# Transposing the experts' gathered rows with DMA transfers in place of TensorE and VectorE

### Which function is being tuned?

```python
def _L0_ffn_ref(x, gate_w, expert_w):
    scores = jnp.einsum('bsh,eh->bse', x, gate_w)
    chosen = jnp.argmax(scores, axis=-1)
    onehot = jax.nn.one_hot(chosen, gate_w.shape[0], dtype=x.dtype)
    expert_out = jnp.einsum('bsh,efh->bsef', x, expert_w)
    return x + jnp.einsum('bsef,bse->bsf', expert_out, onehot)

x = L0_attn_x                      # (2, 8192, 1024) float32, 8 experts
xn = _layernorm(x, axis=-1)
s = _L0_attn_ref(xn, ...)          # 16 heads, 2 KV heads, window of 256
g = _silu(_L0_ffn_ref(xn, L0_ffn_gate_w, L0_ffn_expert_w))
x = x + s * g
```

### Which lines change?

The chunk's transposes on TensorE and the copy on VectorE go. SyncE issues one transposing transfer per chunk, from the gathered rows to `xT`. `xT` has three buffers instead of two, and the gathered rows four instead of five. The loads of the x tiles move from SyncE's queue to ScalarE's, four after each silu of chunks 15 to 18. The first output projections wait for VectorE's last attention output where they waited for the last copies.

```diff
-NXR = 5
+NXR = 4
...
-        xT = [QX[:, b * 1024:(b + 1) * 1024] for b in range(2)]
-        xr = [QX[:, 2048 + b * 1024:3072 + b * 1024] for b in range(3)] + [X[:, b * 1024:(b + 1) * 1024] for b in range(2)]
+        xT = [QX[:, b * 1024:(b + 1) * 1024] for b in range(2)] + [X[:, 1024:2048]]
+        xr = [QX[:, 2048 + b * 1024:3072 + b * 1024] for b in range(3)] + [X[:, 0:1024]]
...
-            def load_xt(t):
-                E.dma_start(out=x_t[t], in_=x_halo[128 + t * 128:256 + t * 128, :]).then_inc(s_xt[t], 16)
...
-            for t in range(NT):
-                if t % 4 == 0:
-                    E.wait_ge(s_z, 16 + t // 4)
-                load_xt(t)
+            def ffn_transpose(c):
+                E.wait_ge(s_xr[c % NXR], 16 * (c // NXR + 1))
+                if c == 0:
+                    E.wait_ge(s_q, 4 * NT)
+                if c >= 3:
+                    E.wait_ge(s_z, c - 2)
+                E.dma_start_transpose(out=xT[c % 3].rearrange("p (c q) -> p c q", c=HB),
+                                      in_=xr[c % NXR]).then_inc(s_xT[c % 3], 16)
+
+            for c in range(NS):
+                ffn_transpose(c)
...
-            def ffn_transposes(c):
-                n = piece["f", c]
-                E.wait_ge(s_xr[c % NXR], 16 * (c // NXR + 1))
-                E.wait_ge(*copied(n - 2))
-                for hb in range(HB):
-                    ins = E.transpose(psT[:, bank(n) + hb * 128:bank(n) + (hb + 1) * 128],
-                                      xr[c % NXR][:, hb * 128:(hb + 1) * 128], id_bf)
-                ins.then_inc(s_tr, 1)
...
-                E.wait_ge(*copied(piece["f", c]))
+                E.wait_ge(s_xT[c % 3], 16 * (c // 3 + 1))
...
-                        ins = E.matmul(z[:, half * 512:half * 512 + 512], xT[c % 2][:, hb * 128:(hb + 1) * 128], w,
+                        ins = E.matmul(z[:, half * 512:half * 512 + 512], xT[c % 3][:, hb * 128:(hb + 1) * 128], w,
...
-                    E.wait_ge(*copied(piece["f", NS - 2]))
-                    E.wait_ge(*copied(piece["f", NS - 1]))
+                    E.wait_ge(s_oev, 2 * NW)
...
-            ffn_transposes(0)
...
-                    ffn_transposes(c + 1)
...
-            def ffn_in(c):
-                n = piece["f", c]
-                E.wait_ge(s_tr, n + 1)
-                if c >= 2:
-                    E.wait_ge(s_z, c - 1)
-                E.tensor_copy(out=xT[c % 2], in_=psT[:, bank(n):bank(n) + 1024]).then_inc(s_tb[n % 2], 1)
...
-            ffn_in(0)
             for c in range(NS):
-                if c + 1 < NS:
-                    ffn_in(c + 1)
                 ffn_add(c)
...
             for c in range(NS):
                 ffn_silu(c)
+                if 15 <= c < 19:
+                    E.wait_ge(s_z, c + 1)
+                    for t in range(4 * (c - 15), 4 * (c - 14)):
+                        E.dma_start(out=x_t[t], in_=x_halo[128 + t * 128:256 + t * 128, :]).then_inc(s_xt[t], 16)
```

More of the change, by code:

```diff
@@ L181, in build_program @@
         s_xr = [sem(f"s_xr{i}") for i in range(NXR)]
+        s_xT = [sem(f"s_xT{i}") for i in range(3)]
         s_z = sem("s_z")
@@ L206, in build_program @@
                 piece["p", u - 1, i - 1] = len(piece)
-        for c in range(NS):
-            piece["f", c] = len(piece)
         def wq_half(h, r):
```

### Where does the old version spend its time?

How to read it: one execution, slowest core, us unless ns; L and a number is a source line. 1 busy time by engine, 2 the same in 40 slices (tenths; PEclk the granted TensorE clock), 3 DMA queues, 4 the chain that set the end, 5 groups by cost and what they waited for, 6 DMA issues and landing times.

```text
span 492.3 us, 11700 instructions; the slowest of 8 cores (477.4 to 492.3 us)
## 1 busy us (share of the span) xinstructions
PE 361.9 (74%) x3994; PEld 244.9 (50%) x3994; DVE 296.4 (60%) x496; ACT 221.7 (45%) x453; POOL 180.8 (37%) x133
## 2 busy tenths in 40 slices
PE   0005696888888778887777855799999879999930
PEld 0004575667676667676665634455555334444410
DVE  2302266687777787777786686344444332199993
ACT  0203378777787887788886644032222112000000
POOL 2000444054541345443244202156664202166664
PEclk9999889899998999999999966799999899999985
DMA  8960009849497694959868193448965999794433
GB/s 223 291 180 6 23 24 147 155 99 175 99 180 140 126 203 94 164 128 157 167 103 137 23 153 81 133 131 181 205 181 106 204 248 332 223 360 164 162 137 128
DMA packets 47111, 75.94 MB, mean 154 GB/s; under 512 B 22096, under 2 KB 22224, under 8 KB 47056
## 3 DMA queue, kind: packets, MB, share of 16 engines
q0 software_dynamic: 15296, 31.48, 36.3%
q1 hardware_dynamic: 27056, 30.94, 23.4%
q10 hardware_dynamic: 4704, 12.78, 7.0%
HBM read 71.80 MB, written 18.61 MB: 184 GB/s over the span
## 4 chain that ended last, share of the span: by engine, by line
PE 38%; issue 18%; DMA 17%; DVE 16%; ACT 6%; DVEq 2%; POOL 1%; POOLq 1%; ACTq 0%; SPq 0%
PE psA L512 11%; PE psB L403 11%; DMA edge<-edge_r 7%; DMA g_d<-PP,QX 7%; PE psP L434 4%; DVE nmx L608 3%; DVE W L746 3%; ACT QX L828 3%; DVE QX L599 3%; PE psA L417 2%; DVE OT L625 2%; PE psB L386 2%; PE psB L456 2%; PE psB L383 2%; PE psP L487 2%
## 5 line engine op out<-in xcount | busy, mean ns | idle before, releaser
L850 ACT ACTIVATE PP<-psA,nmx 128x288 bf16<-128x288 f32 x256 | 114.4, 503 | 46.0 <-DVE nmx L608 42.4
L608 DVE TENSOR_REDUCE nmx<-psA 128x2 f32<-128x576 f32 x128 | 95.9, 753 | 44.9 <-PE psA L422 43.7
L289 POOL TENSOR_SCALAR QX<-X,stats,rstd 128x1024 bf16<-128x1024 f32 x14 | 52.9, 3779 | 124.5 <-PE psP L434 95.9
L512 PE MATMUL psA<-W,QX 128*128 x368 | 87.0, 392 | 0.5 <-DVE QX L730 0.5
L403 PE MATMUL psB<-QX,W 128*128 128x128 bf16 x1024 | 70.4, 224 | 8.0 <-DVE QX L599 5.2
L403 PEld LDWEIGHTS psB<-QX,W 128*128 128x128 bf16 x1024 | 61.6, 100 | 9.9 <-issue 9.9
L860 ACT COPY PP<-psP 128x768 bf16<-128x768 bf16 x64 | 51.1, 799 | 19.6 <-PE psP L434 18.7
L434 PE MATMUL psP<-c_bf,PP 128*128 128x128 bf16 x576 | 51.4, 229 | 9.5 <-ACT QX L828 7.9
L512 PEld LDWEIGHTS psA<-W,QX 128*128 128x128 bf16 x368 | 36.2, 101 | 41.8 <-issue 5.8
L456 PE MATMUL psB<-KV,PP 128*128 128x65 bf16 x384 | 34.8, 198 | 23.9 <-DVE OT L625 19.8
L417 PE MATMUL psA<-KV,QX 64*128 64x288 bf16 x256 | 39.0, 301 | 14.8 <-ACT PP L850 14.6
(11 more groups left out here) (106 smaller groups left out, 503.5 us busy)
## 6 DMA issues: line engine op xcount, KB each, us to landing
W<-expert_t POOLq DMA_DIRECT2D x8, 2048.0 KB, 20.7
W<-x_halo SPq DMA_DIRECT2D x20, 512.0 KB, 24.1
y<-W ACTq DMA_DIRECT2D x16, 512.0 KB, 2.7
X<-x_halo SPq DMA_DIRECT2D x14, 512.0 KB, 8.4
W<-wq ACTq DMA_DIRECT2D x4, 1024.0 KB, 29.1
xn_d<-QX SPq DMA_DIRECT2D x16, 256.0 KB, 6.4
W<-g_d SPq DMA_DIRECT2D x16, 256.0 KB, 8.5
PP<-wo POOLq DMA_DIRECT2D x8, 256.0 KB
```

What stands on the lines that cost most here:

```text
L289: E.tensor_scalar(out=xnbf[ch % 2], in0=x_ch[ch], scalar1=stats2[:, (ch % 2) * 2:(ch % 2) * 2 + 1], scalar2=rstd[:, ch % 2:ch % 2 + 1], op ...
L512: ins = E.matmul(z[:, half * 512:half * 512 + 512], xT[c % 2][:, hb * 128:(hb + 1) * 128], w, start=(hb == 0), stop=(hb == HB - 1))
L608: E.reduce_max(nmx[:, (k % 4) * 2:(k % 4) * 2 + 2], psA[:, at:at + 1024].rearrange("p (a b) -> p a b", a=2)[:, :, 0:288], axis=AX, negate= ...
L850: ins = E.activation(out=P[w % 2][:, g * 1152 + i * 288:g * 1152 + (i + 1) * 288], in_=psA[:, at + g * 512:at + g * 512 + 288], func=AF.Ex ...
```

### How fast was the old version?

| what | value |
|---|---|
| median of 3 runs | 491.23 us |
| the profiled execution: time | 494.16 us |
| the profiled execution: span of the slowest core | 492.3 us |
| TensorE matmul busy, share of the span | 361.9 us, 74% |
| VectorE busy | 296.4 us, 60% |
| ScalarE busy | 221.7 us, 45% |
| GpSimd busy | 180.8 us, 37% |
| expert matmuls (L512), 368 of them | 87.0 us |
| transposes of gathered rows (L487), 184 of them | 15.0 us |
| copies of the transposed rows (L730), 23 of them | 15.7 us |

### What did the forecast say?

It took TensorE to bound the early expert chunks, then transfers, with scatters of 11 us from 380.00. Terms -4 (TensorE) + 5 (start) + 3 and + 4 (DMA load) gave +8: 499 us, between 485 and 516.

### Did it help?

The kernel now needs 8.9% more time.

The changed kernel took 536.0 us (median of 4 runs, 533.61 to 543.42) against 491.38 us before in the same comparison (4 runs). The ratio is 1.0891, with a 95% interval from 1.0829 to 1.0953: 44.6 us slower by the medians. Executions that count as slow stay out of the ratios, as here the one of 543.42 us; the profiled execution with the x loads held back, further down, is another (537.13 us).

The account below looks back on a forecast made before the run.

Parts of the forecast that it names:

- The transfer's price: Expert stage: each 256 KB transfer, at 192 GB/s of a stage 0.92 busy, takes an estimated 1.25 us of all DMA engines.
- Half of it shows: Expert stage: half the transfers' DMA time lengthens six weight-load chunks, 3 us, and the last seven chunks, 4 us.
- the 0.59 early: Early expert stage before the change: the DMA engines' busy share, against 0.92 during output weight loads and 0.99 during x loads.
- The later start: First expert matmul: transfers queue on SyncE behind the last head transpose, so it starts near 318.5, 5 us late.
- TensorE's saving: Sixteen chunks before the scatter chain: 0.45 us less TensorE each, at most 7 us, counted as 4 with four row buffers.
- The rival: Expert stage: transfers fit gaps, scatters take 8 instead of 11 us; gives 483 us; faster by over 0.2% had chance 0.24.

### Why was the prediction wrong?

The prediction was 499 us, slower by 8, between 485 and 516. The direction was right, the size was not: 536.0 us, 44.6 us slower.

**The main cause** is the load that the 23 transposing transfers put on the 16 DMA engines in a stage whose gathers, weight loads, scatters and x loads need the same engines. On core 3 one transfer of 256 KB took 2.18 us of all engines, and over the first 16 chunks the engines' share rose from 0.64 of 64 us to 0.94 of 80 us, with the rate hardly changed (159 and 166 GB/s). Four runs divide the 8.9%. With four row buffers and the moved x loads but TensorE's transposes kept, the kernel took 500.4 us (ratio 1.0106). With transposing transfers added to that which no engine waits for, 516.8 us (1.0452): load alone, 16 us. With the whole chain in place but a copy of 32 KB where each transfer stood, 507.1 us (1.0279). With ordinary copies of the full 256 KB, 519.1 us (1.0486). With the transposing ones, 536.0 us (1.0891). So of the 8.9%, about 1% is the buffer and the x loads, another 2% the longer chain with hardly any load on it, 2% the bytes, and 4%, 17 us by the medians and 20 by the ratios, the transposing form of those bytes. The division is between runs, and each ratio is uncertain by 0.6 to 1 per cent. It also depends on what waits: load that nothing waits for costs 3.5 of the 9, and taking nearly all load off the finished change gives 6 back. The 2.7 between are paid only where the chain waits for transfers among that load. Whether the 4% of the form is all load is not shown: even at its quickest a transposing transfer landed later than the ordinary copy (3.0 us after its issue against 2.2). The likeliest rival, a loop of row buffers too short for the longer chain, falls: with the fifth buffer given back the kernel took 534.5 us, no change that can be measured.

**The transfer's price was right for a transfer alone, and mis-sized for one among traffic.** The prediction took 256 KB at the rate of a busy stage, an estimated 1.25 us of all engines. Where only transposing transfers ran, on core 3 of the changed kernel from 318 to 320 us, this is what one took: 1645 packets in 98.0% of 2 us, 19 ns of one engine each, so 1.26 us for the 1056 packets of a transfer.

```profile
q1 hardware_dynamic: 1645, 0.40, 98.0%
```

That the two agree is luck, for the rate used is one of gathers and weight loads, in packets of some 2.7 KB (2831 for 7.60 MB from 330 to 370 us of the kernel before), and the transposing transfer goes in packets of about 250 bytes. Among the gathers, weight loads and scatters from 320 to 400 us a packet of it took 33 ns and the transfer 2.18 us; an ordinary copy of the same bytes in its place took 0.70. The Trainium skill ("Advanced Engine Details and Errata", X-Bar Transpose) says that transposing DMAs are as fast as regular ones on this chip; beside other traffic, as here, the measured 2.18 against 0.70 us differs, and the measurement decides.

**"Half of it shows" failed most.** The prediction charged half of the load in the six chunks of the weight loads and in the last seven, 7 us in all, and none in the chunks between. It read the 0.59 early as room to spare. But 16 transfers of 2.18 us are 35 us, and 64 us at 0.64 leave only 23 us free; at the 1.26 us of a transfer alone they would be 20 us. The stage turned from one bound by TensorE into one bound by transfers: the first 16 chunks took 17.4 us more on core 3 although TensorE had less to do, and the tail, from the 17th chunk to the reload of the results, 18.6 us more where the prediction had 4. In the tail the transposing transfers met the x loads: one of them stood for 25.87 us in the chain.

**The later start was right in size on core 3, in part by luck.** It was put at 5 us, because the first transfer stands behind the last head transposes and the rows take one more landing; core 3 shows 318.84 against 313.57, 5.3 us. The parts differ: an issue took some 1.2 us where 2.4 were estimated, and the landing came 3.4 us after it where 2.5 were. From core to core the difference runs from -1 to +11 us, and with TensorE's transposes kept and the buffer and x loads changed core 3 started at 305.1, so single executions do not fix the 5 us.

**TensorE's saving did not come.** It was counted as 4 us. With the 32 KB copies, where the transposes are gone and hardly any load was added, a chunk took 4.18 us on core 1 against 4.09 on the same core with the transposes kept: TensorE was busy 60 of 67 us there, and waited in the rest.

**The rival** to the other side was that x loads, issued after each silu, would let the scatters through sooner. The last scatters came later instead: the reload that waits for them started at 466.0 us on core 3 against 424.7. With the x loads held back behind the last expert matmul the kernel still took 532.3 us: what the tail won (60 to 43 us on one core) the combining stage mostly gave back (66 to 78 us).

### What carries over to other kernels?

Before work goes from an engine to the transfers, count the DMA engines' free time over the whole stage (length times one less the share), and hold it against the new transfers' number of packets and their time beside that traffic, not their bytes. Alone on the engines a transfer of 256 KB took 1.26 us of them, in the stage 2.18. That stage was two thirds full: with 23 such transfers added that no engine waited for, the gathers' median from issue to landing rose from 4.3 to 6.4 us, and the kernel's time from 500.4 to 516.8 us. Where PSUM can take the result, eight transposes of 0.45 us in all on TensorE, with VectorE's copy of 0.68 us behind them that TensorE hardly waited for (0.5 us in the whole stage), can be the cheaper path. The Trainium skill ("VectorE: DVE Perf Modes", Rules for kernel authors) says the same of a 128x128 transpose: TensorE if PSUM will do as the destination, the DMA path otherwise; the runs of 500.4 us with TensorE's transposes and 536.0 us with transfers agree.

### What did the runs show of the hardware?

The price of a packet fell far less than its size. From 320 to 400 us of the changed kernel the transposing transfers' 14,784 packets held the 16 engines 30.5 us, 33 ns of one engine for a packet of 248 bytes; in the run with ordinary copies in their place, those copies' 2160 packets took 15.0% of 70 us, 78 ns for one of 1.8 KB. A seventh of the bytes cost two fifths of the time. The price also rises with the traffic: where only transposing transfers ran, the same small packet took 19 ns.

A transposing transfer met by x loads can stand very long, and the loads with it. On core 6 of the changed kernel the longest took 30.4 us from issue to landing (median 6.7), and the view by stretch (DMA share and GB/s last) shows hardly any bytes moved while the first eight x loads were under way, 6 to 54 GB/s at a share of up to 1.11, the rate back only from 412 us on:

```profile
404.00:406.00 2.00, 0.00 (x0) 0.00 (x0) 0.00 (x0) 0.00 (x0) 0.98 (x1) 0.50 0.05 6
406.00:408.00 2.00, 0.00 (x0) 0.00 (x0) 0.00 (x0) 0.00 (x0) 0.00 (x0) 0.50 0.52 26
408.00:410.00 2.00, 0.00 (x0) 0.00 (x0) 0.00 (x0) 0.00 (x0) 0.00 (x0) 0.50 1.11 45
410.00:412.00 2.00, 0.00 (x0) 0.00 (x0) 0.00 (x0) 0.00 (x0) 0.00 (x0) 0.50 0.36 54
412.00:414.00 2.00, 0.00 (x0) 0.00 (x0) 0.00 (x0) 0.00 (x0) 0.00 (x0) 0.50 0.95 336
```

What holds them there stays open, but it took both. The longest landing was 25 to 33 us on four cores of the changed kernel; on four cores each it was at most 20.8 us with the x loads held back, and 16.5 with ordinary copies beside the same x loads. It isn't the main cause: with the x loads held back the kernel gained 4 us by the medians and 8 by the ratios.

TensorE's gaps also cost clock. After the stretch without matmuls from 420 to 432 us on core 3 the granted clock stood at 0.50, the 1.2 GHz level, and the next two chunks took 10.00 us; at full clock two took 7.07.
